# Second cross attention: scaled negative scores and a minimum in place of a maximum and a separate scaling

## What was changed

The reduction with the mask gets the scale -1/16 (before 1.0), a minimum in place of the maximum, and a start value of the other sign; so it writes the masked scores times -1/16, and its row minimum is the exponential's bias itself. The scaling instruction and the `link` between the two are gone, and the exponential's own scale becomes -1.

```diff
-  act.activation(smd[:, k % 2, :], smd[:, k % 2, :], ACT.Exp, bias=nmax[:, k:k + 1], scale=1.0 / 16.0,
+  act.activation(smd[:, k % 2, :], smd[:, k % 2, :], ACT.Exp, bias=nmax[:, k:k + 1], scale=-1.0,
                 accum_out=sums[:, k, 0:1]).then_inc(sem["expd_done"], 1)
...
   pair = scores[:, 2 * (k % 2):2 * (k % 2) + 2, :].rearrange("p a n -> p (a n)")
-  link(v.tensor_tensor_reduce(smd[:, k % 2, :], pair, maskb[:, :], 1.0, MASKED * 100.0, ALU.add, ALU.max,
-                              mx[:, k:k + 1]))
-  v.tensor_scalar(nmax[:, k:k + 1], mx[:, k:k + 1], -1.0 / 16.0, None, ALU.mult).then_inc(sem["sm_ready"], 1)
+  v.tensor_tensor_reduce(smd[:, k % 2, :], pair, maskb[:, :], -1.0 / 16.0, -MASKED * 100.0, ALU.add, ALU.min,
+                         nmax[:, k:k + 1]).then_inc(sem["sm_ready"], 1)
```

## The program it belongs to

```python
energy = jnp.einsum('nqhd,nkhd->nhqk', qh, kh)
energy = jnp.where(mask == 0, jnp.float32(-1e+20), energy)
attention = jax.nn.softmax(energy / jnp.float32(EMBED ** 0.5), axis=3)   # EMBED = 256
out = jnp.einsum('nhqk,nkhd->nqhd', attention, vh)
```

## The kernel as it stood

| | us |
|---|---|
| median of 3 runs (lowest, highest) | 509.57 (507.22, 509.6) |
| profiled execution, its own time | 506.15 |
| its span, first to last instruction | 504.4 |
| TensorE busy in the span | 430.5 (85%) |
| VectorE busy | 358.8 (71%) |
| ScalarE busy | 200.2 (40%) |
| granted TensorE clock, mean share of full speed | 0.939 |
| `max_d`, 32 reductions with the mask (line 1423) | 38.8 busy, 1214 ns each |
| exponential, 32 (line 826) | 36.8 busy, 1150 ns each |
| scaling of the maximum, 32 (line 1425) | 153 to 155 ns each, from 298.1 to 380.3 |

### One profiled run, no edit

How to read it: one execution, slowest core, us unless ns; L and a number is a source line. 1 busy time by engine, 2 the same in 40 slices (tenths; PEclk the granted TensorE clock), 3 DMA queues, 4 the chain that set the end, 5 groups by cost and what they waited for, 6 DMA issues and landing times.

```text
span 504.4 us, 8478 instructions
## 1 busy us (share of the span) xinstructions
PE 430.5 (85%) x3279; PEld 336.5 (67%) x3279; DVE 358.8 (71%) x893; ACT 200.2 (40%) x399; POOL 117.3 (23%) x118
## 2 busy tenths in 40 slices
PE   5998999999999994208589758999997888899994
PEld 3886888888888892104244436777775554799994
DVE  2886989978776425889731478889886676977772
ACT  1545453526421010125000277666662142366660
POOL 5145098550000000000000286666400100000000
PEclk8999999999999996558799979999999998999998
DMA  7990200000000208990432899784209000039700
GB/s 244 354 253 4 85 0 2 0 1 0 2 1 11 73 0 285 372 344 0 146 122 69 180 266 246 225 231 105 85 1 334 2 1 1 0 106 299 266 1 22
DMA packets 38345, 59.79 MB, mean 119 GB/s; under 512 B 1152, under 2 KB 31376, under 8 KB 38304
## 3 DMA queue, kind: packets, MB, share of 16 engines
q1 hardware_dynamic: 38304, 59.23, 38.6%
HBM read 58.97 MB, written 0.26 MB: 117 GB/s over the span
## 4 chain that ended last, share of the span: by engine, by line
PE 66%; DVE 17%; issue 7%; DMA 4%; ACT 3%; POOL 1%; SPq 1%; POOLq 0%; DVEq 0%; ACTq 0%
PE bank L1779 11%; PE scores L1742 9%; PE scores L2086 5%; PE scores L2269 5%; PE bank L2116 3%; PE bank L2287 3%; PE scores L2101 3%; PE scores L1761 2%; PE bank L2101 2%; PE scores L1634 2%; PE scores L2287 2%; DMA sb_xnt<-in_ctxt 2%; DMA sb_ctx<-in_ctx 2%; PE scores L2018 1%; PE bank L1795 1%
## 5 line engine op out<-in xcount | busy, mean ns | idle before, releaser
L826 ACT ACTIVATE sb_prob<-sb_prob,sb_nmax 128x1024 f32<-128x1024 f32 x32 | 36.8, 1150 | 28.8 <-DVE sb_nmax L1425 28.8
L555 POOL TENSOR_TENSOR sb_rstd<-sb_var,sb_half 128x2 f32<-128x2 f32 (+1 forms) x5 | 3.8, 765 | 178.0 <-DVE sb_var L959 120.7
L1634 PE MATMUL scores<-sb_identb 128*128 128x512 bf16 x101 | 29.1, 453 | 14.7 <-DVE sb_pt L1321 12.8
L1742 PE MATMUL scores<-sb_cols_hi,sb_qs 128*128 128x512 f32 x128 | 39.0, 406 | 1.3 <-ACT sb_prob L711 1.1
L709 ACT ACTIVATE sb_prob<-scores,sb_nmax 128x1024 f32<-128x1024 f32 x16 | 17.8, 1114 | 54.7 <-DVE sb_nmax L1066 54.7
L1423 DVE CUSTOM_DVE_ANT_0 sb_prob<-scores,sb_maskb 128x1024 f32<-128x1024 f32 x32 | 38.8, 1214 | 0.6 <-PE scores L2086 0.6
L620 POOL TENSOR_TENSOR sb_kd<-sb_xnt,sb_kd 64x1024 fp32r<-64x1024 f32 x16 | 37.9, 2376 | 1.9 <-DVE sb_xl L965 0.9
L1634 PEld LDWEIGHTS scores<-sb_identb 128*128 128x128 bf16 x101 | 11.2, 114 | 30.3 <-issue 20.7
L1060 DVE TENSOR_REDUCE sb_mx<-scores 128x1 f32<-128x1024 f32 x16 | 19.6, 1224 | 13.6 <-PE scores L1747 13.5
L1779 PE MATMUL bank<-sb_pt,sb_ctx 128*128 128x256 f32 x128 | 29.0, 379 | 0.0
L2086 PE MATMUL scores<-sb_kd,sb_qd_hi 128*128 128x512 f32 x64 | 24.5, 466 | 4.5 <-DVE sb_qd_lo L1407 4.0
(11 more groups left out here) (512 smaller groups left out, 1176.1 us busy)
## 6 DMA issues: line engine op xcount, KB each, us to landing
sb_xnt<-in_ctxt SPq DMA_DIRECT2D x16, 512.0 KB, 6.8
sb_ctx<-in_ctx SPq DMA_DIRECT2D x6, 1024.0 KB, 11.3
sb_ring<-in_w1b SPq DMA_DIRECT2D x4, 1024.0 KB, 8.1
sb_ring<-in_w2b SPq DMA_DIRECT2D x4, 1024.0 KB, 8.8
sb_wA<-in_w1b SPq DMA_DIRECT2D x4, 1024.0 KB, 5.2
sb_wA<-in_w2b SPq DMA_DIRECT2D x4, 1024.0 KB, 7.9
sb_ring<-in_w2a SPq DMA_DIRECT2D x3, 1024.0 KB, 7.6
sb_ring<-in_w1a SPq DMA_DIRECT2D x2, 1024.0 KB, 7.3
```

The source lines that it names most:

```text
L826: act.activation(smd[:, k % 2, :], smd[:, k % 2, :], ACT.Exp, bias=nmax[:, k:k + 1], scale=1.0 / 16.0, accum_out=sums[:, k, 0:1]).then_inc ...
L1634: mm(bank, identb[:, :], identb[:, :].unsqueeze(1).broadcast_to([P, 4, P]), start=True, stop=True)
L1742: mm(bk(j), qs[k % 2][:, part, c, :], columns[:, c, j * 512:(j + 1) * 512], start=n == 0, stop=n == 3 * KC - 1)
```

## On the chip

The kernel now needs 0.54% less time.

| | before | after |
|---|---|---|
| median of 14 runs, us | 507.53 | 504.14 |
| lowest, highest, us | 505.19, 509.6 | 502.66, 508.14 |
| profiled execution: time, span, us | 506.15, 504.4 | 506.7, 504.9 |
| mean granted clock of the profiled execution | 0.939 | 0.936 |

The ratio of after to before is 0.9946, with a 95% interval of 0.9924 to 0.9968: 2.7 us faster, 1.6 to 3.9. The kernel's time scatters by some 5 us from one execution to the next, before and after alike, and the profiled execution after the change is one of the longer ones, so the spans of the two traces can't be set against each other; single stages can.

What follows compares the result with a forecast made beforehand. It took the chain of waits through the scaling to bound the attention's fill and drain, TensorE the middle; 0.66 + 0.21 us plus hundredths per wait made 0.9 to 1.1 us, giving 508.6 us, between 506.3 and 510.2.

Steps and rivals of the forecast that it cites:

- What bounds the attention: Attention: a chain of waits including the scaling while filling (294 to about 315 us) and draining (from about 376), TensorE between.
- That the release counts, and not VectorE's work: Fill and drain: removing the scaling and moving the exponential's release forward gains 0.9 to 1.1 us in all.
- The size in the stage: Attention: 0.66 us in filling, 0.21 in draining, some hundredths per wait removed; 0.9 to 1.1 us in all.
- the filling: Attention from 294 to about 315 us: scaling four times on the chain, 0.15 + 3 x 0.17 = 0.66 us gained.
- the draining: Attention from about 376 us: scalings of 0.04 and 0.17 us on the chain, 0.21 us gained.
- the middle: Attention between filling and draining: TensorE alone on the chain, so an earlier bias only makes ScalarE wait elsewhere; no gain.
- The reduction with a minimum and a scale runs no slower: Every attention tile: the large reduction keeps its size, so its duration of about 1.2 us was taken as unchanged.
- The way to 524 us: Rival: reduction at twice its length of about 1.2 us, VectorE pacing every tile, giving 524 us; no chance given.
- price of 0.6 us a tile: Slower-reduction rival: some 25 attention tiles would each cost about 0.6 us, giving 524 us.
- a clock of 1.00 from one stretch in the middle of the attention: Stretch from 334 to 342 us: TensorE busy for all 8.00 us at the full granted clock of 1.00.
- The base: Whole kernel: 509.57 us, the median of three runs, from which 1.0 was taken to give 508.6.
- The rival of 5.4 us: All 32 attention tiles: VectorE paces TensorE, 32 x 0.17 = 5.4 us gained, giving 504.1 us; no chance given.

Runs made afterwards that it cites:

- a kernel whose stage was 5.9 us longer than before: Changed kernel with the release behind four linked scalings in tiles 0 to 6 and 29 to 31; ratio 1.0061 against the kernel before.

## Looking back

### Why the prediction was wrong

- **What bounds the attention: right.** The prediction said that the scaling lies on the chain while the attention fills and drains, and that TensorE alone sets the pace between. By the start of the eighth tile 0.75 us were gained, over the next 21 tiles only 0.23 more. With the change in the 22 middle tiles alone the stage lost 0.2 us; with the change in the end tiles alone the fill had its whole 0.75.
- **That the release counts, and not VectorE's work: right.** With the scaling back on VectorE behind the release the stage kept 1.0 of its 1.3 us. So VectorE doesn't pace every tile, which would have been worth 5.4 us.
- **The size in the stage: somewhat small.** 0.9 to 1.1 us were forecast, 90.59 to 89.27 us is 1.3: 0.75 in the filling, 0.33 in the draining, and 0.23 in the middle, which had been put at nothing.
- **The reduction with a minimum and a scale runs no slower: right,** 1212 ns against 1214. The way to 524 us by a reduction of twice the length did not arise. Its price of 0.6 us a tile was low, too: VectorE was busy for 7.36 of the 8.00 us in which some three tiles pass, so another 1.2 us a tile less the scaling would have cost some 0.8 (an estimate from these).
- **The step that failed: the stage's gain was taken as the program's, and all that lies outside the attention was put at nothing.** The time fell to 504.14 us, below the range of 506.3 to 510.2; the ratio of 0.9946 is 2.7 us, and repeats gave 0.9936 and 0.9943. Some 1.4 of the 2.7 us come from outside the attention and go with TensorE's granted clock: 0.9395 of full speed on average over 38 executions with the change, 0.9346 over 76 without, at 0.26 us for each 0.001. In traces, four with the change and three without (one of each with a reduction in place of an addition), the stages behind the attention take 3.0 us less (116.0 and 119.0 us), while those ahead of it take 1.4 us more. Behind it the same instructions take 115.1 to 115.5 us where the clock stays at 1.00, and 119.4 and 120.5 us where it is 0.97 and 0.95 on average. The prediction had read a clock of 1.00 from one stretch in the middle of the attention, though the mean over the execution was 0.939, and hadn't asked what happens outside.
- **The base was high.** 508.6 was 509.57 less 1.0; the median of three runs, 509.57, became 507.53 over fourteen. Two of the 4.5 us by which the forecast missed are that. From 507.53 the same sum gives 506.5, still 2.4 us above the measured time.
- **The rival of 5.4 us hit the number by luck.** If VectorE paced all 32 tiles, the time was to be 504.1 us, and 504.14 was measured. But the stage gave 1.3 us and not 5.4; the high base and the clock outside made up the rest.

The main cause as far as it is shown: half of the 2.7 us is the scaling and its link, which stood in the ring reduction, exponential, turning, reduction while the pipeline fills, four times 0.19 us, and in its drain; taking them off the release shortened the stage by 1.3 us in each of three traces. The other half goes with TensorE's granted clock outside the stage. In each of four traces with the change it falls to half at some 34 us (twelve matmuls take 4.61 us there instead of 3.05), in none of three without; behind the attention it is at 0.98 to 1.00 with the change and at 0.95 to 0.98 without, where 0.95 cost some 5 us against 1.00. Why the change should move these stretches stays open. A collision between VectorE and GpSimd was tried as the cause and is not it: with the colliding addition replaced the kernel before became slower (508.97 us against 507.48), not faster, and behind the attention GpSimd works for only 2.29 us. An earlier end of the stage alone doesn't explain it either: a kernel whose stage was 5.9 us longer than before took 115.2 us behind it, as little as any. The Trainium skill, "TensorE: Matmul & The Clock Gate", Part 1, says that the gate's watch on TensorE's activity is free-running, so that the same kernel meets it at another phase in each run; the traces agree that one kernel's clock differs from run to run (0.927 to 0.945 for the kernel before). A shift of the mean between two kernels needs a further reason, and no run here shows it.

### What to carry to other kernels

An instruction of 0.15 us between two engines is worth its time only where its release is on the ring that paces the stage; count the passages in fill and drain, and take the tiles in the middle as nearly free when another engine is busy throughout. Compare stages inside the traces before believing a difference of half a per cent between whole programs, the stages ahead of and behind the changed one too, and list the mean clock of every run beside its time: here half of the gain went with the clock. Where GpSimd works beside VectorE, look for short VectorE operations that grew, since a shift of 0.2 us decides whether one slips in or waits.

### What the hardware showed

- **Some VectorE operations wait for the end of a GpSimd operation.** The addition of two SBUF tensors took 0.23 us alone and 2.37 us when it began 0.1 us after a GpSimd operation of 2.38 us. A second case is the copy of the inverse sums, here in the kernel after, without and with GpSimd beside it:

```profile
341.80 0.96 DVE L1439 COPY sb_xa<-sb_rinv 128x128 f32<-128x128 f32 x1
...
362.55 0.23 DVE L1439 COPY sb_xa<-sb_rinv 128x128 f32<-128x128 f32 x1
```

```profile
341.63 1.04 POOL L618 CAST sb_kd<-sb_xnt 128x1024 fp32r<-128x1024 f32 x1 [1.70 <-PE scores L2085]
```

  It began 0.17 us behind the cast and ended 0.09 us behind its end (341.80 + 0.96 = 342.76 against 341.63 + 1.04 = 342.67). The Trainium skill, "SBUF — State Buffer", section "SBUF: two separate sides", says that VectorE and GpSimd share a pair of ports that the first to start holds for its whole operation while the other blocks; of VectorE's operations it names those with two SBUF inputs and those in a mode that uses both ports. The addition here agrees, and the copy waits in the same way. The large reduction, with its scores in PSUM and its mask in SBUF, kept its 1206 to 1224 ns in all 32 tiles, with GpSimd at work beside it or not, and a reduction in place of the addition took 0.29 us beside a cast. So the change, which moved this copy 0.2 us towards the cast's start, made it longer, 0.96 us instead of 0.79, at no cost, since VectorE had the time.
- **The mean clock of one unchanged kernel** ran from 0.927 to 0.945 in 12 executions; the span was 503.4 us at 0.945 and 509.7 at 0.928: more than the change is worth. From the first product with the output weights on, the same instructions took 117.05 us in one execution of this kernel and 119.38 in another, at 0.98 and 0.97 of full clock over the first 100 us.
